# Quantised attention: the scores of a pair's second step issued behind the first sum and distance matmuls

### Which function is being tuned?

```python
def _L1_xattn_ref(x, cond, Wq, bq, Wkv, bkv, Wp, bp):
    q = (x @ Wq + bq).reshape(1, B * N, H, hd)
    kv = (cond @ Wkv + bkv).reshape(1, -1, 2, H, hd)
    k, v = (kv[:, :, 0], kv[:, :, 1])
    scale = 1.0 / np.sqrt(hd).astype(np.float32)
    ...
    q = _fq_sym(q, axis=-1)            # rounded to 127 levels of the row's largest
    k = _fq_sym(k, axis=-1)
    v = _fq_sym(v, axis=2)
    attn = jnp.einsum('bhqd,bhkd->bhqk', q, k)
    attn = jax.nn.softmax(attn.astype(jnp.float32), axis=-1)
    attn = _fq_unsigned(attn, axis=-1)  # rounded to 255 levels of the row's largest
    out = jnp.einsum('bhqk,bhkd->bhqd', attn, v)
    out = jnp.transpose(out, (0, 2, 1, 3)).reshape(B, N, C)
    return out @ Wp + bp
```

### What does the change do?

In TensorE's loop over pairs of steps, the scores of the second step are issued after the first sum and the following distance, and ahead of the weighing, where they came right behind the scores of the first step.

```diff
                 for n in range(0, STEPS, PAIRED):
                     if this_head:
                         score(n)
-                        score(n + 1)
                     total_of_pair(n)
                     gap(n + 1)
                     if this_head:
+                        score(n + 1)
                         weigh((n - WEIGH_LAG) // PAIRED)
                     total_of_pair(n + 1)
                     gap(n + 2)
```

### What does the profiler show before the change?

One profiled execution on the slowest core, in us unless ns is written; L12 is line 12 of the kernel. 1 busy time (PEld: TensorE's weight loads), 2 busy tenths in 40 slices (PEclk: granted clock), 3 DMA queues, 4 the chain that ended last, 5 costly groups with the idle time before them and its releaser, 6 DMA issues. The chain is left out here.

```text
span 6447.1 us, 98965 instructions
## 1 busy us (share of the span) xinstructions
PE 5805.9 (90%) x27490; PEld 2165.4 (34%) x27490; DVE 4025.4 (62%) x11026; ACT 3680.9 (57%) x5075; POOL 1052.1 (16%) x1046
## 2 busy tenths in 40 slices
PE   8995978597779999999999999999999987999999
PEld 5552334242322222222222222222222223444444
DVE  6773341244778888888888888888888863122211
ACT  2221031011169999999899989998999981011110
POOL 6771000012512021202110211111011100000000
PEclk9997999798999999999999999999999998999999
DMA  3332101422320111011011101110111002000000
GB/s 99 98 102 93 38 18 59 148 59 66 81 43 22 25 27 20 22 26 28 17 26 26 25 19 24 27 24 19 25 27 23 22 13 106 20 31 22 26 7 13
DMA packets 327969, 260.16 MB, mean 40 GB/s; under 512 B 224502, under 2 KB 241174, under 8 KB 327336
## 3 DMA queue, kind: packets, MB, share of 16 engines
q1 hardware_dynamic: 327464, 254.19, 15.8%
HBM read 159.12 MB, written 52.02 MB: 33 GB/s over the span
## 5 line engine op out<-in xcount | busy, mean ns | idle before, releaser
L2025 ACT ACTIVATE x_expd<-x_ps_s,x_k_step_h 128x1024 f32<-128x1024 f32 x2048 | 2280.7, 1116 | 21.7 <-PE x_ps_s L1963 11.0
L2098 DVE TENSOR_SCALAR x_levels<-x_expd 128x1024 bf16<-128x1024 f32 x2048 | 1519.4, 743 | 40.8 <-ACT x_expd L2025 32.0
L2086 DVE CUSTOM_DVE_ANT_0 x_larger<-x_ps_side,x_gaps 128x512 bf16<-128x512 f32 x2008 | 1386.0, 690 | 68.0 <-PE x_ps_side L1944 47.4
L2037 ACT ACTIVATE x_gaps<-x_ps_side 128x512 f32<-128x512 f32 x2008 | 1194.4, 595 | 179.0 <-PE x_ps_side L1932 154.5
L1963 PE MATMUL x_ps_s<-x_q_aug,x_k_aug 102*128 102x512 bf16 x4096 | 1089.3, 386 | 54.7 <-ACT x_expd L2025 53.3
L1981 PE MATMUL x_ps_d<-x_expd,x_ones 128*32 128x512 f32 x8208 | 1095.6, 611 | 0.0
L1944 PE MATMUL x_ps_side<-x_k_peak,x_q_peak 96*128 96x512 bf16 x2008 | 797.1, 397 | 86.3 <-DVE x_part_peak L2086 80.7
L1932 PE MATMUL x_ps_side<-x_k_peak,x_q_peak 96*128 96x512 bf16 x2008 | 779.2, 388 | 82.5 <-issue 57.1
L1944 PEld LDWEIGHTS x_ps_side<-x_k_peak,x_q_peak 96*128 96x128 bf16 x2008 | 193.9, 97 | 1309.1 <-DVE x_part_peak L2086 1226.3
L1963 PEld LDWEIGHTS x_ps_s<-x_q_aug,x_k_aug 102*128 102x128 bf16 x4096 | 393.3, 99 | 601.0 <-ACT x_expd L2025 276.7
L2393 ACT ACTIVATE f_inner<-f_ps_a,f_bias_a 128x512 f32<-128x512 f32 x128 | 88.0, 687 | 668.6 <-PE f_ps_a L2343 668.5
(11 more groups left out here) (309 smaller groups left out, 5269.7 us busy)
## 6 DMA issues: line engine op xcount, KB each, us to landing
a_x<-in_x SPq DMA_DIRECT2D x64, 256.0 KB, 3.8
x_q_peak<-qT SPq DMA_DIRECT2D x32, 384.0 KB
x_k_aug<-kT SPq DMA_DIRECT2D x32, 384.0 KB
x_exp_sum<-inverses SPq DMA_DIRECT2D x33, 256.0 KB
a_c<-in_ctx SPq DMA_DIRECT2D x32, 256.0 KB, 4.0
a_graw<-kernel_padded SPq DMA_DIRECT2D x32, 256.0 KB, 4.0
base<-a_x SPq DMA_DIRECT2D x32, 256.0 KB, 2.9
hidden<-a_hid SPq DMA_DIRECT2D x32, 256.0 KB, 2.9
```

Source lines behind the costliest of these rows:

```text
L2025: act.activation(expd[n % RING][:], ps_s[n % 2][:], ACT.Exp, bias=LN_P_LEVELS, scale=k_step_h[:, kt:kt + 1]).then_inc(exp_ready, 1)
L2037: act.activation(gaps[g % 2][:], bank, ACT.Abs).then_inc(gap_used, 1)
L2086: dve.tensor_tensor_reduce(larger[g % 2][:], bank, gaps[g % 2][:], 0.5, LOWEST, ALU.add, ALU.max, part_peak[:, tile, pair:pair + 1]).then_ ...
L2098: dve.tensor_scalar(levels[n % LEVEL_RING][:], expd[n % RING][:], ROUNDER, ROUNDER, ALU.add, ALU.subtract).then_inc(rounded, 1)
```

### How fast was the old version?

| | |
|---|---|
| time, median of 3 | 6456.6 us (6435.01 to 6458.64) |
| profiled execution | 6448.81 us, its span 6447.1 us |
| busy: TensorE, VectorE, ScalarE | 5805.9, 4025.4, 3680.9 us |
| exponentials, L2025 | 2048, mean 1116 ns |
| distances read, L2037 | 2008, mean 595 ns |
| idle of ScalarE ahead of L2037 | 179.0 us, of which 154.5 us ended by the distance matmul L1932 |
| attention | about from 1.82 ms to 5.25 ms of the span |

### Did it help?

Change in run time: +4.8%.

The changed kernel takes 6762.5 us (median of 4, 6760.0 to 6763.7), the kernel before 6453.1 us beside it: ratio 1.048, 95% interval 1.0464 to 1.0496, so 309 us slower. The prediction was 6860 us, slower by 405. (The prediction started from the 6456.6 us measured first.)

A forecast was written before the change was run, and what follows sets the result against it. The prediction took the first half of each pair as bound by the 1.33 us loop through VectorE and the single sum bank. 930 pairs x 0.435 us = 405 us, added to 6456.6, gave about 6860 us, range 6740 to 6960.

The forecast's parts named there:

- The step on the pair: Sum to sum through VectorE stays 1.33 us, the second half grows from 1.73 to 2.16: pair 3.49 us, 0.43 or 0.44 more.
- The way to a faster kernel that the prediction named: Sum's wait not binding, pair stays 3.05 us, ScalarE loses 154.5 us of waiting: about 6300 us; faster by over 0.5%: 0.04.
- the count of pairs: Of 1024 pairs in 16 heads, 930 were counted as affected, at 0.435 us each: 405 us.
- The reason given for the uncounted pairs: Some 6% of the stage at half clock, where slower scores fill the loop anyway; head edges hide some too.

### Why was the prediction right on the pair and too high on the total?

**Main cause.** A sum matmul may start only when VectorE has read the sum before it, since there is one bank for sums. From one sum to the next that takes 1.33 us: 0.53 us until VectorE is released, 0.69 us of comparison, and the rest for its result and the signal back. The old order put 1.30 us of TensorE's work in there (sum, distance, four score matmuls), so the wait cost almost nothing. The change moved two score matmuls, 0.43 us, to the other side of the sum. The loop did not get shorter; TensorE stands idle 0.45 us in it, and the other half of the pair grew from 1.73 to 2.16 us. The median pair went from 3.05 to 3.48 us. Over the pairs where it counts that is more than the 309 us (6453.1 to 6762.5); other parts of a head gave some back, as told below.

**The runs that show it.** With one of the two score matmuls put back the pair was 3.27 us and the kernel 6587.6. With the four values' matmuls of the weighing moved into the hole instead, the pair was 3.29 and the kernel 6631.5: the hole takes other work for free, and moving the values' part of the weighing earlier made the changed kernel faster, so its wait for the levels is not the cost. With two banks for the sums and half of the distance's columns read, the changed order ran its pair in 3.03 us, the kernel in 6397.1, against 6384.2 for the old order with two sum banks and the full read: 0.2% between them.

**The step on the pair was right**: that the loop keeps its length and the other half takes on the moved matmuls, so 1.33 + 2.16 = 3.49 us, was forecast. Between three sums of the trace 3.49 us was measured, with an idle of 0.46 forecast and 0.45 measured. The way to a faster kernel that the prediction named, ScalarE losing its 154.5 us of waiting for distance matmuls, did not come: that wait rose to 455.7 us.

**What the step left out**: the distance has one bank too. When the sums got a second bank, the pair fell only to 3.24 us (6591.1 us), because the distance then waited for ScalarE's read of the one before, 1.07 us from distance to distance. This second loop is hidden behind the longer one in the changed kernel: shortening ScalarE's read alone left the pair at 3.48 us (6756.6 us).

**The step that failed is the count of pairs.** The prediction took 930 pairs at 0.435 us, 405 us. Measured are 311 us from the first head's start to the last pair, as much as about 720 pairs at 0.43. All 1024 pairs at 0.43 would be 440 us. Of that 129 us did not come, and the prediction had allowed for 35. The last head has side items in its first 24 pairs only, so 40 pairs had no loop to wait for: it grew by 11 us in place of 27. In each of the other 15 heads, pairs 57 to 63 grew by 1.2 us in place of 3.0, and the step over to the next head fell from 9.18 to 6.39 us; together that is 75 us. The other 38 us are single pairs that were long already, the 35th above all (4.54 to 3.87 us in the mean).

**The reason given for the uncounted pairs held in part.** The prediction named head edges, and 6% of the stage at half clock, where slower scores would fill the loop. The edges are where most of the missing 129 us lie. Whether slower scores hid the loop anywhere no run shows by itself, but the clock itself changed with the order. In the middle of a head, ahead of the 35th pair, ScalarE reads out the weighed sums, and TensorE stands (first line from the kernel before, second from the kernel after):

```profile
3078.45 0.98 PE L1963 MATMUL x_ps_s<-x_q_aug,x_k_aug 102*128 102x512 bf16 x2 [1.66 <-ACT x_expd L2025]
```

```profile
3191.53 0.39 PE L1932 MATMUL x_ps_side<-x_k_peak,x_q_peak 96*128 96x512 bf16 x1 [1.47 <-ACT x_gaps L2037]
```

Behind the stop of 1.66 us the granted clock fell to its lower level, 0.5, in all 15 heads. Behind the stop of 1.47 us it fell in 6 of the 15. Two 35th pairs of the changed kernel show what that is worth (us of the pair, then PE, PEld, DVE, ACT, POOL busy with instructions, then the granted clock):

```profile
3191.36:3194.61 3.25, 2.98 (x19) 0.85 (x19) 1.91 (x6) 3.11 (x5) 0.00 (x0) 1.00 0.03 3
3899.38:3904.21 4.83, 4.66 (x20) 1.19 (x21) 2.42 (x8) 3.21 (x6) 0.00 (x0) 0.65 0.02 2
```

At full clock the pair took 3.25 us, with part of it at the lower level 4.83. From the first exponential to the last TensorE was at the lower level for 215 us before and 154 us after.

Near a head's end a third thing counts: the kernel before already waited there, for VectorE. In its timeline the rounding of the exponentials to levels (L2098), 0.69 us elsewhere, takes 0.90 and 2.00 us while GpSimd prepares the next head's keys:

```profile
3170.28 0.90 DVE L2098 TENSOR_SCALAR x_levels<-x_expd 128x1024 bf16<-128x1024 f32 x1
3170.41 0.39 PE L1944 MATMUL x_ps_side<-x_k_peak,x_q_peak 96*128 96x512 bf16 x1 [0.75 <-DVE x_part_peak L2086]
...
3170.78 2.40 POOL L1454 TENSOR_TENSOR x_k_pair<-x_k_pair,x_k_parts 128x1024 f32<-128x1024 f32 x1
...
3171.72 2.00 DVE L2098 TENSOR_SCALAR x_levels<-x_expd 128x1024 bf16<-128x1024 f32 x1
...
3174.40 0.39 PE L1944 MATMUL x_ps_side<-x_k_peak,x_q_peak 96*128 96x512 bf16 x1 [0.75 <-DVE x_part_peak L2086]
```

Its clock was full in this stretch, by the same table:

```profile
3166.00:3172.00 6.00, 5.25 (x35) 1.66 (x28) 6.00 (x15) 5.05 (x7) 5.58 (x4) 1.00 0.01 1
3172.00:3176.00 4.00, 3.25 (x21) 1.02 (x21) 4.00 (x9) 3.13 (x5) 2.48 (x2) 1.00 0.00 0
```

The pair is 3.99 us there (3170.41 to 3174.40), VectorE is busy all the time and TensorE already idle 0.75 us a pair, so less of the moved work shows in the time: the 63rd pair, the last one here, takes 3.92 us in the mean of the first 15 heads, before and after alike. The Trainium skill says in "SBUF — State Buffer", section "SBUF: two separate sides", that VectorE and GpSimd share a pair of ports, which one of them holds for a whole instruction while the other blocks, if VectorE runs in a two-port mode, or reads two SBUF inputs beside a GpSimd operation that reads SBUF. By that page the long roundings are such blocks if they run in a two-port mode, which no run here shows; their times agree. The 2.00 us rounding began at 3171.72, inside a GpSimd operation that ran from 3170.78 to 3173.18, and ended about 0.55 us behind that one's end. All 231 roundings of the kernel before that took over 0.78 us began inside a GpSimd operation, and 228 of them ended 0.55 or 0.56 us behind its end; of the 1718 that began outside one, none took over 0.70 us.

**What stays open.** Why the step into the next head got 2.79 us shorter, 42 us over 15 heads, was not tried. In both kernels TensorE and ScalarE stop there, with nothing in the profile that they wait for; TensorE's stop was 3.80 us before and 2.47 us after at one such place:

```profile
3181.75 0.61 PE L1932 MATMUL x_ps_side<-x_k_peak,x_q_peak 96*128 96x512 bf16 x1 [3.80 <-issue]
```

```profile
3301.32 0.39 PE L1932 MATMUL x_ps_side<-x_k_peak,x_q_peak 96*128 96x512 bf16 x1 [2.47 <-issue]
```

The first row is of the kernel before, the second of the kernel after. The runs with one sum bank and a score moved, wholly or in half, all had 6.4 to 6.8 us at that step; the kernel before had 9.2 and the three runs with two sum banks 9.5 to 10.6. The order alone does not set it: in the changed order with two sum banks and the full read, the step took 10.5 to 11.8 us in the first ten heads and 6.8 to 7.2 in the next four, within one execution.

### What carries over to other kernels?

Here, work between two matmuls that share one single-buffered bank was free up to the length of the loop through that bank's reader, and work moved out of that place left idle time there and added its whole length elsewhere. So before reordering, measure each single-buffered loop from start to start (1.33 us through VectorE and 1.07 us through ScalarE here) and add up what the engine does in it; behind the longest loop the next one waits. And count the affected instances by stretch, from the trace: where another engine already sets the pace, as at the ends of the heads here, less is lost. A stop that gets shorter or longer can also move the granted clock, so the clock of the same stretch belongs into the comparison.

### What did the runs show of the hardware that was not expected?

The reader's own time is only half of such a loop through a single bank: VectorE's comparison of 0.69 us makes a loop of 1.33 us, since VectorE was released 0.53 us after the sum matmul's start, and ScalarE's absolute value of 0.60 us makes one of 1.07 us.

A rounding on VectorE that began inside a GpSimd operation stretched in the kernel before from 0.69 to as much as 2.00 us. Of the 231 that took over 0.78 us, 228 ended 0.55 or 0.56 us behind GpSimd's end.

A stop of TensorE of 1.66 us was followed by the lower clock in 15 of 15 heads, one of 1.47 us in 6 of 15, and in the latter kernel the pair behind it took 3.25 us at full clock and 4.7 to 4.8 us where the clock fell.

And giving the old order a second sum bank moved its median pair only from 3.05 to 3.02 us but the kernel by 1.1%: single longer pairs inside a head (3.39 and 3.33 us before) went down to 3.03, and pairs 57 to 63 of a head together from 27.3 to 25.2 us.
